# Gammas loaded behind the mask's first read, and x and two weight loads held until the mask tiles have landed

## The edit

In SyncE's `setup`, the load of the gammas moves from ahead of the mask rows' write to behind the first mask read. The load of `pad` moves ahead of `x_f`. SyncE then waits until both mask reads of layer 0 have landed, and only then issues `x_f` of group 0, the weights `v0`, `v1` (load V_W), and the weights `k1` (load 1), which ScalarE's queue issued before. The rest of the loads follow in their old order. No step list changes.

```diff
--- before.py
+++ after.py
@@ -752,15 +752,17 @@
                 sp.dma_start(dam_in[:, :, :, :], t["dam"]).then_inc(dam_loaded, 16)
                 early = [next(steps) for _ in range(EARLY_LOADS)]
                 load(early[0][0], early[0][1][1])
-                sp.dma_start(gam[:, 0, :], bass.AP(t["gammas"].tensor, 0, [[0, P], [1, L * 2 * UH]])).then_inc(gammas_in, 16)
 
                 sp.wait_ge(dam_ready, 1)
                 sp.dma_start(dam_rows_dram, dam_rows[:, :]).then_inc(dam_out, 16)
                 sp.wait_ge(dam_out, 16)
                 bring_dam(sp, 0, 0)
+                sp.dma_start(gam[:, 0, :], bass.AP(t["gammas"].tensor, 0, [[0, P], [1, L * 2 * UH]])).then_inc(gammas_in, 16)
+                sp.dma_start(pads[:, :], t["pad"]).then_inc(pads_in, 16)
+                sp.wait_ge(toeplitz_in[0], 16 * 2)
                 load(early[1][0], early[1][1][1])
-                sp.dma_start(pads[:, :], t["pad"]).then_inc(pads_in, 16)
                 bring_small(sp, V_W)
+                bring_small(sp, 1)
                 for bank in range(2):
                     bring_dam(sp, 1, bank)
                 for g, step in early[2:4]:
@@ -1069,7 +1071,6 @@
                            ).then_inc(zeros_ready, 1)
             act.wait_ge(dam_out, 16)
             bring_dam(act, 0, 1)
-            bring_small(act, 1)
             act.wait_ge(gamma_ready, 1)
             nc.scalar.activation(gam[:, 1, :], gam[:, 1, :], ACT.Exp, scale=-1.0).then_inc(act_step, 1)
             act.wait_ge(act_step, 2)
```

## The program it belongs to

```python
def gen_dam(alphas, E, bmask):
    g = -jnp.log(E + 1e-05)
    y_soft = jax.nn.softmax(alphas + g, axis=-1)
    idx = jnp.argmax(y_soft, axis=-1)            # one of two, for each head and position
    ...                                          # spread along the diagonals of (H, S, S)

def attention(q, k, v, src_mask, dam, zero_pad, gammas):
    scores = jnp.einsum('bhqd,bhkd->bhqk', q, k) / math.sqrt(dk)
    sc = jax.nn.softmax(jnp.where(dam[None], scores, NEG), axis=-1) * ...
    dist = jnp.sqrt(jnp.clip((sc.sum(-1, keepdims=True) - jnp.cumsum(sc, -1)) * pos, 0.0, None))
    te = jnp.clip(jnp.exp(dist * -jax.nn.softplus(gammas)[None]), 1e-05, 100000.0)
    scores = jax.nn.softmax(where_masked(scores * te), axis=-1)
    return jnp.einsum('bhqk,bhkd->bhqd', scores, v)

y = transformer_layer(1, ctx, ctx, ctx, True, P(0))      # layer 0: needs ctx
x = transformer_layer(1, x, x, x, False, P(1))           # layer 1: needs x
x = transformer_layer(0, x, x, y, True, P(2))
return cross_attention_and_layernorm(x, ctx_1024, mask)
```

## The kernel as it stood

| what | value |
| --- | --- |
| device time, median of 3 runs | 385.8 us |
| the profiled execution's own time | 386.0 us |
| its span on the slowest core (cores 380.9 to 384.3) | 384.3 us |
| busy: TensorE / VectorE / ScalarE / GpSimd | 364.1 / 341.9 / 310.6 / 107.5 us |
| chain that ended last, by engine | PE 48%, DVE 37%, ACT 7%, issue 4% |
| bytes moved by DMA on that core | 16.36 MB |
| granted TensorE clock, mean on the slowest core | 0.985 |

### Its profile

One profiled execution on the slowest core, in us unless ns is written; L12 is line 12 of the kernel. 1 busy time (PEld: TensorE's weight loads), 2 busy tenths in 40 slices (PEclk: granted clock), 3 DMA queues, 4 the chain that ended last, 5 costly groups with the idle time before them and its releaser, 6 DMA issues.

```text
span 384.3 us, 10051 instructions; the slowest of 8 cores (380.9 to 384.3 us)
## 1 busy us (share of the span) xinstructions
PE 364.1 (95%) x3544; PEld 276.8 (72%) x3544; DVE 341.9 (89%) x888; ACT 310.6 (81%) x1269; POOL 107.5 (28%) x236
## 2 busy tenths in 40 slices
PE   8599799999999999999999999999999999999992
PEld 4476476787778778866778788788778866787561
DVE  3789989999999999999999999899999888717883
ACT  4179989899999969889999999967878798274780
POOL 4003031323422061343211352330623242103421
PEclk9799989999999999999999999999999999999999
DMA  2899961040000100000000200000000000000001
GB/s 69 180 230 204 333 214 37 3 96 3 2 3 3 53 17 29 1 3 2 3 2 3 84 1 2 2 4 2 0 29 3 0 2 2 2 1 2 1 29 55
DMA packets 7756, 16.36 MB, mean 43 GB/s; under 512 B 3138, under 2 KB 3710, under 8 KB 6940
## 3 DMA queue, kind: packets, MB, share of 16 engines
q1 hardware_dynamic: 7004, 15.10, 13.8%
q10 hardware_dynamic: 704, 0.64, 0.8%
HBM read 14.66 MB, written 1.07 MB: 41 GB/s over the span
## 4 chain that ended last, share of the span: by engine, by line
PE 48%; DVE 37%; ACT 7%; issue 4%; DMA 1%; POOL 1%; SPq 0%; DVEq 0%; POOLq 0%; ACTq 0%
PE gen_ps L827 12%; DVE X L1246 7%; PE gen_ps L997 6%; PE gen_ps L947 5%; DVE E L1233 4%; PE gen_ps L835 4%; PE gen_ps L901 3%; PE scores_ps L883 3%; ACT X L1085 3%; DVE tok L1325 3%; DVE X L1259 3%; PE scores_ps L873 3%; DVE nm L1224 2%; DVE res L1298 2%; ACT E L1085 2%
## 5 line engine op out<-in xcount | busy, mean ns | idle before, releaser
L1085 ACT ACTIVATE X<-X,nm 128x128 f32<-128x128 f32 x192 | 69.2, 371 | 7.9 <-DVE nm L1268 7.7
L1085 ACT ACTIVATE E<-scores_ps,nm 128x128 f32<-128x128 f32 x192 | 67.3, 377 | 9.2 <-DVE nm L1224 9.0
L1398 POOL TENSOR_TENSOR X<-X,later_keys 128x256 f32<-128x256 f32 x48 | 35.3, 757 | 106.0 <-DVE X L1259 106.0
L827 PE MATMUL gen_ps<-f_buf,up_w 128*128 128x256 f32 x256 | 58.5, 382 | 0.2 <-DVE f_buf L622 0.2
L997 PE MATMUL gen_ps<-down_w,hidden 128*128 128x256 f32 x256 | 57.9, 380 | 0.0
L1224 DVE TENSOR_REDUCE nm<-scores_ps 128x8 f32<-128x1024 f32 x40 | 48.4, 1213 | 5.5 <-PE scores_ps L873 3.9
L827 PEld LDWEIGHTS gen_ps<-f_buf,up_w 128*128 128x128 f32 x256 | 47.4, 190 | 7.9 <-issue 1.1
L997 PEld LDWEIGHTS gen_ps<-down_w,hidden 128*128 128x128 f32 x256 | 47.7, 190 | 6.9 <-DVE hidden L652 0.2
L1246 DVE SCALAR_TENSOR_TENSOR X<-E,rz,pos_f 128x128 f32<-128x128 f32 x192 | 47.2, 315 | 0.7
L1085 ACT ACTIVATE XX<-scores_ps,nm 128x128 f32<-128x128 f32 x128 | 45.1, 393 | 3.1 <-DVE nm L1224 2.1
L1085 ACT ACTIVATION_READ_ACCUMULATOR E<-scores_ps,nm 128x1 f32 x192 | 41.7, 217 | 0.0
(11 more groups left out here) (141 smaller groups left out, 759.4 us busy)
## 6 DMA issues: line engine op xcount, KB each, us to landing
up_w<-in_up SPq DMA_DIRECT2D x2, 1024.0 KB, 11.1
down_w<-in_down SPq DMA_DIRECT2D x2, 1024.0 KB, 13.2
small_w<-in_small_w SPq DMA_DIRECT2D x3, 512.0 KB, 10.6
norms<-in_norms SPq DMA_DIRECT2D x1, 1536.0 KB, 12.0
small_w<-in_small_w SPq DMA_DIRECT2D x1, 1280.0 KB, 8.1
ctx_f<-in_ctx_f SPq DMA_DIRECT2D x4, 256.0 KB, 3.4
x_f<-in_x_f SPq DMA_DIRECT2D x4, 256.0 KB, 3.5
ctx_t<-in_ctx_t SPq DMA_DIRECT2D x4, 256.0 KB, 5.7
```

Of the source, the lines that this page charges most:

```text
L827: mm = nc.tensor.matmul(ps[:, i * T:(i + 1) * T], w[:, k, c * P:(c + 1) * P], src[:, k, :], start=(k == 0), stop=(k == C - 1))
L1085: a = nc.scalar.activation(dst[:, to:to + n], src[:, at:at + n], ACT.Exp, bias=minus_max[:, h:h + 1], accum_out=sums[:, h:h + 1])
L1398: ins = nc.gpsimd.tensor_tensor(part, part, later, ALU.add)
```

## Measured

Slower: a run takes 1.2% more time than it did.

| | before | after |
| --- | --- | --- |
| device time, median of 5 runs | 385.61 us | 390.23 us |
| ratio, 95% interval | | 1.0118 (1.0105 to 1.0131) |
| span of the slowest core / mean of the eight | 384.3 / 382.3 us | 388.6 / 387.1 us |
| granted TensorE clock, by core | 0.984 to 0.989 | 0.979 to 0.983 |

The kernel became 4.6 us slower. One run of 434.71 us is left out of the ratio: one die of it ran at a much lower clock.

The account below looks back on a forecast made before the run. The prediction took a serial chain from the gammas' load through VectorE to the first scores, not TensorE's work, as the bound at the start. 5.0 us later minus 0.2 gave 390.6 us, range 388.8 to 392.2.

Parts of the forecast that it names:

- The start is a serial chain from the gammas to the first scores: First 20 us: the gammas' load, VectorE's constants and `k_f` lead to the first scores, 6.9 us after the gammas land.
- Nothing behind the first scores takes up the slip: After the first scores: no slack absorbs the later start, 5.0 us likeliest, as the plan's order is fixed.
- 5.0 us later: Kernel start: gammas land at about 12.2 us, so VectorE's chain starts 3.7 to 5.5 us later, likeliest 5.0.
- x and the two weight loads leave later and hold nobody: Early loads: they leave at 12.6 us instead of 8.1; their users shift by 5 us, later transfers by 4 or less.
- Minus 0.2 for a calmer queue: Early transfers: a calmer queue takes 0.2 us off the 5.0 us slip.
- An earlier mask alone gives nothing: Before the first scores: the mask landed at 12.98 us but `k_f` is written only from 13.15, so no gain.
- The low clock shifts along: TensorE, 15 to 30 us: the low clock behind its idle time (0.81 granted) should shift with the later start.
- The strongest way to the other side: Kernel start: gammas by 9.5 us, mask by 11, full clock some 4 us sooner, ending at 384.5 us; faster had 0.03.

## Afterwards

### Why the prediction was right, and where its terms were off

The forecast was 390.6 us (388.8 to 392.2), slower; it took 390.23 us against 385.61.

**The main cause.** The gammas' 24 KB, moved behind the write and the first read of the mask, land later (used from 10.8 us on instead of 6.0 in the mean of the cores), and this makes the kernel slower. VectorE waits for them in program order ahead of its constants and of `k_f`, so their lateness reaches TensorE's first score products, from which on all work runs as before. With the gammas' load put back and everything else of the change kept, the kernel took 385.26 us (0.9992 of before, interval 0.9981 to 1.0002). With the gammas alone moved it took 392.86 us.

**"The start is a serial chain from the gammas to the first scores."** Right. From the first use of the gammas to `k_f`, TensorE's first score operand, 5.94 us pass on every core, before and after. With the position constants built ahead of the wait, that stretch was 1.8 us, and the kernel took 386.51 us although the gammas were as late (10.7 us).

**"Nothing behind the first scores takes up the slip."** Right in the mean. The mean start of the score products moved from 13.00 to 17.66 us and the mean span from 382.3 to 387.1. The rest of the span is 369.26 us before and 369.42 after in the mean, and 368.7 to 370.3 us on all sixteen cores of the two traces. These 1.6 us between cores go with TensorE's granted clock. Before, the three cores with the long rest (370.0 to 370.3) have a mean clock of 0.984 or 0.985, the other five 0.987 to 0.989. After, the rest is the longer the later the clock is back at 1.00: 7.5 us behind the start of the score products on core 2 (369.0 us), 9.3 on core 0 (370.0), and the other six cores between them in this order.

**"5.0 us later."** Right in size (4.8 us in the landing, 4.7 in the score products), but by two errors that cancelled. The issue was put at 8.1 us and the landing at 12.2. On the mean core they came at 7.0 and 10.8; only the slowest core's gammas landed at 12.57. The prediction was worked out from the slowest core of before, where the gammas landed at 7.20 us; the mean there was 6.01. So both ends of the difference were too late for the mean core, by 1.2 and 1.4 us. That the forecast of 4.8 us lies so near the measured 4.6 is partly luck: from slowest core to slowest core the first score products slipped by 5.4 us (14.08 to 19.44), more than forecast, and the span grew by only 4.3, as the one core took 370.2 us from there and the other 369.2. For a kernel whose time is the slowest core's, a step near the start should be read on all cores: the landing alone spreads from 5.3 to 7.2 us before and from 9.8 to 12.6 after.

**"x and the two weight loads leave later and hold nobody."** Right. They had been put 4.5 us later (12.6 against 8.1). In the mean x was issued 2.7 us later (9.99 against 7.33), and on core 6 TensorE's first products with x start 4.4 us behind its first score products both before (17.77 against 13.38) and after (23.84 against 19.44), with no wait for a transfer.

**"Minus 0.2 for a calmer queue."** This term, what is won by holding x and the two weight loads until the mask has landed, was mis-sized. The hold is worth 2.9 us once the gammas are late: the loss is 7.5 us without it (392.86 against 385.39) and 4.6 with it (390.23 against 385.61). The gammas are used from 12.1 us on without the hold and from 10.8 with it, which is 1.3 of the 2.9. The cores also lie further apart without it: over the runs compared, the slowest core's span is 2.2 us above the mean of the eight, against 1.2 with the hold. The sum stayed right because the landing at 12.2 us, which gave the 5.0, had already been estimated with the hold in place.

**"An earlier mask alone gives nothing."** Right for the time. The first mask matmul came 1.6 us earlier in the mean (11.72 to 10.14), and with the gammas early as well the kernel took 385.26 us, no clear gain over 385.39. But the reason, that `k_f` ends last, was read on the slowest core and did not hold on all: on core 6 before, `k_f` was begun at 11.50 us and the mask's first matmul came at 12.81, so that the score products started 1.88 us behind the start of `k_f`, at 13.38, where they start 0.93 behind it on the seven other cores. There the mask was the last to come, by 0.95 us, as this core's timeline before shows:

```profile
11.50 0.88 DVE L634 TENSOR_SCALAR k_f<-gen_ps,cols 128x256 f32<-128x256 f32 x2
...
12.81 0.64 PE L859 MATMUL scores_ps<-dam_bias,turned_bf 64*64 64x512 bf16 x4 [2.86 <-DMA dam_bias<-dam_rows]
...
13.38 1.98 PE L873 MATMUL scores_ps<-k_f 32*64 32x128 f32 x32
```

**"The low clock shifts along."** This missed. Read in stretches of half a microsecond and averaged over the eight cores, the granted clock falls from 1.00 to 0.50 (2.4 to 1.2 GHz) at 13.4 us before and at 13.1 after, and is back at 1.00 at 20.7 before and at 25.9 after. The low stretch does not move: it begins at the same time and ends 5.3 us later. TensorE had run next to nothing ahead of its fall, since 8.9 us on core 1 before and since 10.3 us on core 6 after. Core 6 before, then after:

```profile
15.00:30.00 15.00, 15.00 (x87) 11.41 (x80) 11.29 (x30) 9.98 (x40) 0.00 (x0) 0.73 0.75 171
15.00:30.00 15.00, 10.56 (x89) 8.50 (x90) 11.70 (x34) 5.42 (x29) 0.80 (x1) 0.59 0.87 167
```

(columns: stretch, length, busy time of PE, PEld, DVE, ACT and POOL, granted clock, DMA share, GB/s). Most of the added low clock lies in TensorE's idle time, 8.47 us ahead of 19.44 on this core, where it costs nothing. In the mean the full clock is back 7.7 us behind the start of the score products before and 8.3 after, and the rest of the span grew by 0.16 us.

**The strongest way to the other side** asked for gammas landed by 9.5 us and a mask by 11, and hoped that the full clock, back some 4 us sooner, would repay the slip. With the gammas issued ahead of the mask read both came in time, at 9.4 and 10.9 us in the mean, and the kernel still took 388.51 us: the score products started at 16.29 us instead of 13.00, and the clock was back at 1.00 at 25.0 us, later than the 20.7 of before.

### What to carry to other kernels

Before a small load is moved back, look at which engine waits for it and what stands behind that wait in the engine's program: 24 KB that land 4.8 us later cost 4.6 us, because one wait held unrelated constants and the first operand. Moving the wait to where the data is used gave back 3.5 us with the load as late as it was. Delaying large loads to favour a small one pays only if the small one is what the chain ends on: with the gammas early the same delay was worth nothing, with the gammas late 2.9 us.

### What the runs showed of the hardware

VectorE's two copies of 128x2 elements (`v_cols`) took 0.37 us together where GpSimd was idle, in the kernel with VectorE's constants ahead of its wait for the gammas, and 2.07 us in the changed kernel, where GpSimd's memsets ran. The timeline of core 6 after the change shows why the 2.07 are not work:

```profile
13.28 1.61 POOL L1382 MEMSET row_bias<- 128x1792 bf16 x1 [9.26 <-DVE gam L1185]
...
13.75 2.07 DVE L1194 COPY v_cols<-cols 128x2 f32<-128x2 f32 x2
...
14.82 0.97 POOL L1383 MEMSET pad_bias<- 128x1024 bf16 x1
15.02 0.86 DVE L1198 TENSOR_SCALAR res<-res,half_shift 128x128 f32<-128x128 f32 x1
```

By these spans, which are rough for GpSimd, the two memsets end at 14.89 and 15.79 us, and the copies, of 1.17 and 0.88 us in the chain, end at 14.92 and 15.82: each ends with a memset. The operation behind them took 0.86 us here and 0.28 in the other kernel. The Trainium skill, page "SBUF — State Buffer", section "Who interferes with whom", states that VectorE's copies and tensor_scalars in a two-port mode share a pair of ports with GpSimd as an exclusive lock, so that the later one waits for the whole instruction; the ends of these copies agree with it. So some of the 5.9 us behind the gammas are a wait that the landing itself sets off, as the memsets too are released by `gamma_ready`: from the start of the copies to the first operation on `later_keys` 2.21 us pass here (13.75 to 15.96) and 0.76 in the other kernel (5.96 to 6.72). No kernel was run with the memsets alone moved.

The gammas' 24 KB were used 2.98 us after their issue, in the mean, when they were issued ahead of the mask read of small packets, 3.75 behind it, and 5.0 behind it with x and weights on the queues (12.10 less an issue at 7.08). The Trainium skill, page "DMA: Bandwidth & Descriptors", section "Queues, rings and completion order", states that each DMA engine takes a queue's descriptors in the order of its ring; the step from 2.98 to 3.75 us, where the place in the queue is what differs, agrees with it. The step to 5.0 us, where more transfers follow the gammas and ScalarE's queue carries weights too, is not one of that order alone.
